# A three-round graph network with attention: sums in DRAM, spread statistics, wider pieces, a reordered attention loop

## The edit

- Sums in DRAM: in the dense stages of rounds one and three the store writes n (round three: n + x) alone, and GpSimd then adds z * (h - n) to it with an accumulating DMA. VectorE's last addition is dropped there. GpSimd's gathers are spread between these additions.
- Six rows in one piece: partition p of a dense pair holds six neighbouring rows (2304 bytes) instead of three of each unit.
- Spread statistics: destination statistics are taken tile by tile inside round one's dense stage, and the moments are made at once, one step per unit, instead of in five blocks.
- Attention: the edge features are multiplied into the queries in the backward loop; ScalarE adds the 1e-6; moments in two blocks, not five; projections lie in two banks instead of three, so that a bank is free for the turn back; the loop's order is new; rows are turned by a product with the identity instead of TensorE's transpose (the turn back stays a transpose).

```diff
-            return table[bass.ds(start, w * U), :].rearrange("(w p j) c -> p w (j c)", p=P, j=J)
+            return table[bass.ds(start, w * U), :].rearrange("(p w j) c -> p w (j c)", w=w, j=J)
...
-        all1 = Stage(DENSE_UNITS, [dense_rows(h1)], rows=dense_rows(x), norm=True)
+        all1 = Stage(DENSE_UNITS, [dense_rows(h1)], rows=dense_rows(x), norm=True, adds=True)
...
-        all3 = Stage(DENSE_UNITS, [dense_rows(out)], rows=dense_rows(h2), x_rows=dense_rows(x))
+        all3 = Stage(DENSE_UNITS, [dense_rows(out)], rows=dense_rows(h2), x_rows=dense_rows(x), adds=True)
...
                 def store(s, i, k):
-                    sp.wait_ge(blended, s.first + u + w)
+                    if not s.adds:
+                        sp.wait_ge(blended, s.first_blend + u + w)
+                    elif s.adds_x:
+                        sp.wait_ge(n_and_x, s.first_x + u + w)
+                    else:
+                        sp.wait_ge(n_ready, s.first + u + w)
...
+                def add_pair(s, u):
+                    w, k, turn_no = min(2, s.units - u), u % R, u // R
+                    slot = s.pair(k)
+                    pool.wait_ge(stored[slot], s.stores_before[slot] + s.stored_by * (turn_no + 1))
+                    pool.wait_ge(zdiff_done, s.first + u + w)
+                    for dest in s.dests:
+                        pool.dma_start(dest(u, w), pair_of(diff, s, k, w), accum_op=ALU.add).then_inc(added[slot], 16)
...
-                gather(dst_h, x, dst_safe, got_x_dst)
+                for p in range(all1.padded() // 2):
+                    gather_destinations(pool, min(EARLY_DST + 13 * p // 8, E_TILES), min(EARLY_DST + 13 * (p + 1) // 8, E_TILES))
+                    add_pair(all1, 2 * p)
...
-                gather(src_h, h2, src_row, got_h[1])
+                for p in range(all3.padded() // 2):
+                    gather(src_h, h2, src_row, got_h[1], range(min(7 * p // 4, E_TILES), min(7 * (p + 1) // 4, E_TILES)))
+                    add_pair(all3, 2 * p)
...
+                def destination_stats(i, k):
+                    t = R * (i - 1) + k
+                    dve.wait_ge(dst_got[k // J], 16 * J * i)
+                    made = nc.vector.bn_stats(edge_stats[:, bass.ds(E_TILES + t, 1)], dst_h[:, bass.ds(t, 1)])
...
                 def take_diff(s, i, k):
+                    if s.adds or s.after is not None and s.after.adds and R * i + k < R:
+                        wait(dve, added[s.pair(k)], s.adds_before[s.pair(k)] + 16 * s.adds * i)
...
                 def finish(s, i, k):
-                    if old is not None:
+                    if old is not None and not old[0].adds:
                         blend(*old)
...
-            projs = [st.enter_context(nc.psum_tensor(f"att_proj{k}", [P, J, 512], F32)) for k in range(2)]
+            projs = [st.enter_context(nc.psum_tensor(f"att_proj{k}", [P, 2, 512], F32)) for k in range(2)]
+            turn, sums, back = (st.enter_context(nc.psum_tensor(f"att_{n}", [P, 512], F32)) for n in ("turn", "sums", "back"))
...
-                        last = nc.tensor.transpose(turn[0:C, P * j:P * (j + 1)], hs[k % NORM_RING][:, j, :], ident[:])
+                        last = nc.tensor.matmul(turn[0:C, P * j:P * (j + 1)], hs[u % NORM_RING][:, j, :], ident[:], start=True, stop=True)
...
-                        last = nc.tensor.transpose((turn, sums)[n % 2][0:C, P * j:P * (j + 1)], hd[n % NORM_RING][:, j, :], ident[:])
+                        last = nc.tensor.matmul((turn, sums)[n % 2][0:C, P * j:P * (j + 1)], hd[n % NORM_RING][:, j, :], ident[:], start=True, stop=True)
...
-                        last = nc.tensor.transpose(sums[0:M_COLS, P * j:P * (j + 1)], msg[par][:, j, :], ident[:])
+                        last = nc.tensor.matmul(sums[0:M_COLS, P * j:P * (j + 1)], msg[u % 2][:, j, :], ident[:], start=True, stop=True)
...
-            BACK_BLOCK = 8
+            BACK_STARTS, BACK_ENDS = (0, 8), (8, EDGE_UNITS)
+            SRC_STARTS, SRC_ENDS = (0, 25), (25, EDGE_UNITS)
...
+                key_by_query(0)
+                scores(0)
+                for u in range(EDGE_UNITS):
+                    if u:
+                        carry(u - 1)
+                    messages(u)
+                    if u + 1 < EDGE_UNITS:
+                        key_by_query(u + 1)
+                        scores(u + 1)
+                    if u:
+                        mix_up(u - 1)
```

More of the change, by code:

```diff
@@ L48 @@
 RING = 8
+DST_RING = 4
 DEEP_RING = 12
@@ L169, in build @@
         src_got = [sem(f"src_got{k}") for k in range(RING)]
-        got_x_dst = sem("got_x_dst")
+        dst_got = [sem(f"dst_got{k}") for k in range(DST_RING)]
         got_h = [sem(f"got_h{i}") for i in range(ROUNDS - 1)]
@@ L193, in gather_sources, with gather_destinations @@
                                              ).then_inc(src_got[u % RING], 16)
-        EARLY_GATHERS = 9
+        def gather_destinations(pool, first, last):
+            for t in range(first, last):
+                u = t // J
+                if t % J == 0:
+                    wait(pool, dst_got[u % DST_RING], 16 * J * (u // DST_RING))
+                gather(dst_h, x, dst_safe, dst_got[u % DST_RING], (t,))
+        EARLY_GATHERS, EARLY_DST = 9, 18
         with phase() as st:
@@ L316, in invert_root @@
-            nc.vector.tensor_scalar(half, m[:, VAR].bitcast(I32), 1, None, ALU.arith_shift_right).then_inc(step, 1)
+            root_half(m, step)
             dve.wait_ge(step, done + 1)
[L318 to L325, removed]
@@ L493, in decode_ranks @@
                     nc.vector.tensor_tensor(src_row[:], rows_found[:], src_idx[:], ALU.add).then_inc(decoded, 1)
+                for u in range((DENSE_UNITS - 1 - STATS_LAG) // STATS_EVERY + 1, EDGE_UNITS):
+                    source_stats(dve, u)
                 decode_ranks()
@@ L539, in _, with __init__ @@
                 gather_sources(pool, EARLY_GATHERS, E_TILES)
+                gather_destinations(pool, 0, EARLY_DST)
         until_all1.close()
         class Stage:
[L547 to L548 removed]
+            def __init__(self, units, dests, rows=None, weight=None, x_rows=None, x_here=False, norm=False, adds=False):
+                self.units, self.dests, self.rows, self.weight, self.x_rows, self.x_here, self.norm, self.adds = units, dests, rows, weight, x_rows, x_here, norm, adds
                 self.edge, self.adds_x = weight is not None, x_here or x_rows is not None
                 self.stored_by = 16 * len(dests)
[L551 removed]
+                self.first = self.slot0 = self.first_edge = self.first_x = self.first_blend = 0
                 self.after = self.then = None
[L553 removed]
+                self.rows_here, self.marks_here, self.x_here_before, self.stores_before, self.adds_before = ([0] * PAIRS for _ in range(5))
             def pair(self, k):
@@ L577, in build @@
             q.first, q.slot0 = s.first + s.units, s.slot0 + s.padded()
+            q.first_blend = s.first_blend + s.units * (not s.adds)
             q.first_edge, q.first_x = s.first_edge + s.units * s.edge, s.first_x + s.units * s.adds_x
@@ L584, in build @@
                     there[slot] = here[slot] + each * used[n]
-        ALL_UNITS = end.first
+        ALL_BLENDS = end.first_blend
         def following(s, i, k, d):
@@ L629, in build @@
         SBUF_BIAS = 6
-        STATS_AHEAD, STATS_BLOCK = 12, 8
-        STATS_FROM = DENSE_UNITS - STATS_AHEAD
-        STATS_ENDS = [min((b + 1) * STATS_BLOCK, EDGE_UNITS) for b in range(-(-EDGE_UNITS // STATS_BLOCK))]
+        STATS_UNITS_EACH = R // J
+        STATS_TILE0, STATS_END = R, R + E_TILES
+        MOMENTS_AT = STATS_END
         EARLY_X1 = 3
@@ L920, in norm_unit @@
                         norm_dve_edges(s, i, k)
[L922 to L940, removed]
@@ new lines, in edge_moments_at @@
+                def edge_moments_at(u):
+                    m = edge_moment
+                    if u == MOMENTS_AT:
+                        dve.wait_ge(e_seen, EDGE_UNITS + 1)
+                        moment_sums(m, edge_stats, e_step)
+                    if u == MOMENTS_AT + 1:
+                        dve.wait_ge(e_step, 3)
+                        moment_squares(m, e_step)
+                    if u == MOMENTS_AT + 2:
+                        dve.wait_ge(e_step, 5)
+                        moment_variance(m, e_step)
+                    if u == MOMENTS_AT + 3:
+                        dve.wait_ge(e_step, 6)
+                        root_half(m, e_step)
+                    if u == MOMENTS_AT + 4:
+                        dve.wait_ge(e_step, 7)
+                        root_seed(m, e_step)
+                    if MOMENTS_AT + 5 <= u < MOMENTS_AT + 5 + 3 * NEWTON:
+                        n = u - MOMENTS_AT - 5
+                        dve.wait_ge(e_step, 8 + n)
+                        newton_step(m, n % 3, e_step)
+                    if u == MOMENTS_AT + 5 + 3 * NEWTON:
+                        dve.wait_ge(e_step, 8 + 3 * NEWTON)
```

(131 more changed lines are left out.)

259 lines of the change are left out of this document (113 added, 146 removed).

## The computation

```python
edge_index = stack([src, dst])                  # 12500 edges, sorted by dst; x is 50000 x 96 f32
h = maximum(layernorm(x), 0)
state = h
for i in range(3):                              # the GNN
    m = state @ weight[i]
    agg = segment_sum(m[src], dst, 50000)
    gi, gh = agg @ w_ih.T + b_ih, state @ w_hh.T + b_hh
    r, z = sigmoid(gi_r + gh_r), sigmoid(gi_z + gh_z)
    n = tanh(gi_n + r * gh_n)
    state = (1 - z) * n + z * state
x = x + state
h = maximum(layernorm(x), 0)
Q, K, V = h @ Wq + bq, h @ Wk + bk, h @ Wv + bv # 8 heads of 12
E = edge_attr @ We + be
score = exp(clip(sum over a head of (K[src] * Q[dst] / sqrt(12) * E), -5, 5))
x = x + segment_sum(V[src] * score, dst) / (segment_sum(score, dst) + 1e-6)
```

## The kernel as it stood

| stage | from, to us | units | us per unit |
|---|---|---|---|
| first pass over x | 15 to 168 | 131 | DMA share 1.03 (50 to 100 us) |
| round 1, dense | 178 to 443 | 131 | 2.0 |
| round 1, edges | 443 to 600 | 33 | 4.8 |
| round 2, dense | 600 to 838 | 131 | 1.8 |
| round 2, edges | 838 to 963 | 33 | 3.8 |
| round 3, dense | 963 to 1228 | 131 | 2.0 |
| round 3, edges | 1228 to 1369 | 33 | 4.3, with the drain |
| attention | 1369 to 1681 | 33 | 4.41 in the forward loop; a block of moments 3.8 us |

### Profiler output for the unedited kernel

How to read it: one execution, slowest core, us unless ns; L and a number is a source line. 1 busy time by engine, 2 the same in 40 slices (tenths; PEclk the granted TensorE clock), 3 DMA queues, 4 the chain that set the end, 5 groups by cost and what they waited for, 6 DMA issues and landing times. The chain is left out here.

```text
span 1681.2 us, 26583 instructions
## 1 busy us (share of the span) xinstructions
PE 1419.0 (84%) x6450; PEld 1057.7 (63%) x6450; DVE 1448.8 (86%) x3479; ACT 922.4 (55%) x1963; POOL 610.8 (36%) x603
## 2 busy tenths in 40 slices
PE   4997899999788899999999999999999926646773
PEld 2443666666566677777777776666667726644552
DVE  3778799999988889999987799999988857778885
ACT  1222888888766667777733466666633315533330
POOL 6770777100000017760000057740000017766665
PEclk9756899999999999999999999999999965566555
DMA  7995566544311146765543388887743225322220
GB/s 186 305 292 174 155 182 179 156 140 141 109 53 57 59 132 199 205 194 163 173 151 120 116 246 252 253 242 215 219 146 125 85 63 148 90 55 78 83 70 22
DMA packets 206309, 253.67 MB, mean 151 GB/s; under 512 B 24523, under 2 KB 182215, under 8 KB 206221
## 3 DMA queue, kind: packets, MB, share of 16 engines
q1 hardware_dynamic: 177747, 214.16, 42.2%
q0 software_dynamic: 19008, 28.24, 6.8%
q10 hardware_dynamic: 9466, 10.27, 2.1%
HBM read 171.18 MB, written 82.38 MB: 151 GB/s over the span
## 5 line engine op out<-in xcount | busy, mean ns | idle before, releaser
L810 PE MATMUL gates<-w_h,h_t 97*128 97x288 f32 x2952 | 852.3, 414 | 32.2 <-DVE n L966 31.6
L810 PEld LDWEIGHTS gates<-w_h,h_t 97*128 97x128 f32 x2952 | 525.6, 191 | 171.3 <-DVE n L966 62.3
L876 ACT ACTIVATE rz<-gates 128x576 f32<-128x576 f32 x492 | 317.9, 646 | 353.5 <-PE gates L814 184.2
L183 POOL DMA_INDIRECT src_h<-h_table,src_row x198 | 203.5, 1028 | 608.6 <-DMA h_table<-n 548.9
L966 DVE TENSOR_TENSOR n<-gates,rz 128x288 f32<-128x288 f32 x492 | 247.1, 502 | 85.9 <-ACT rz L876 79.9
L824 ACT ACTIVATE h_t<-turn 96x384 f32<-96x384 f32 x492 | 234.6, 477 | 28.9 <-PE turn L779 28.6
L779 PE MATMUL turn<-ident,rows_a 128*96 128x128 f32 x1083 | 179.8, 274 | 32.4 <-issue 32.2
L642 POOL DMA_INDIRECT src_h<-out,src_row x99 | 94.2, 951 | 293.3 <-DMA out<-dst_h 253.8
L999 DVE TENSOR_TENSOR diff<-rz,diff 128x576 f32<-128x576 f32 (+1 forms) x249 | 196.9, 791 | 0.0
L814 PE MATMUL gates<-w_f,agg_t 97*128 97x288 f32 x594 | 196.5, 413 | 0.0
L779 PEld LDWEIGHTS turn<-ident,rows_a 128*96 128x96 f32 x1083 | 127.1, 127 | 105.0 <-issue 56.7
(11 more groups left out here) (168 smaller groups left out, 1626.7 us busy)
## 6 DMA issues: line engine op xcount, KB each, us to landing
h_table<-n SPq DMA_DIRECT2D x162, 288.0 KB, 2.5
rows_a<-h_table SPq DMA_DIRECT2D x162, 288.0 KB
x_rows<-in_x SPq DMA_DIRECT2D x65, 288.0 KB
rows_a<-in_x SPq DMA_DIRECT2D x65, 288.0 KB
rows_b<-in_x SPq DMA_DIRECT2D x65, 288.0 KB
out<-n SPq DMA_DIRECT2D x65, 288.0 KB, 3.6
run_marks<-goes_on SPq DMA_DIRECT2D x48, 288.0 KB, 3.7
att_goes_on<-goes_on SPq DMA_DIRECT2D x33, 156.0 KB
```

Of the source, the lines that this page charges most:

```text
L183: nc.gpsimd.indirect_dma_start(dest[:, t], None, table, bass.IndirectOffsetOnAxis(ap=idx[:, t:t + 1], axis=0)).then_inc(done, 16)
L810: last = nc.tensor.matmul(gates[par][:, j, 0:G3], h_t[par][:, P * j:P * (j + 1)], w_h[:], start=True, stop=True)
L876: nc.scalar.activation(rz[:, s.slot(k)], gates[(s.first + k) % 2][:, :, C:G3], ACTF.Sigmoid).then_inc(rz_ready, 1)
```

## Expected

VectorE was taken to pace dense rounds one and three and attention, with TensorE and ScalarE floors at 1.8 us a unit. Savings 22 + 22 + 25 + 12 + 45 = 126 took 1682 to 1556, plus 6 for traffic 1562; range 1505 to 1635.

## On the chip

The kernel now needs 4.3% less time.

The changed kernel takes 1611.34 us, median of 4 runs (1609.2 to 1615.05), beside 1683.49 us for the kernel before (4 runs as well); the ratio is 0.9571, 95% interval 0.9532 to 0.9611. The profiled execution took 1615.05 us, its span is 1613.3 us.

What follows compares the result with a forecast made beforehand.

Steps and rivals of the forecast that it cites:

- the 6 us set aside for traffic: Whole kernel: 6 us added for the change's extra traffic, taking the forecast from 1556 to 1562 us.
- Round one, 22 us forecast: Round one's dense stage: dropping VectorE's last addition, 0.4 us a unit, leaves 1.85 us a unit and saves 22 us.
- Round three, 22 us forecast from a pace of 1.85 us: Round three's dense stage: the last addition leaves VectorE, the unit goes from 2.0 to 1.85 us, saving 22 us.
- The danger of DRAM traffic: Dense rounds one and three: DRAM additions make units 2.7 us, kernel near 1785 us; chance of slower by over 1%: 0.04.
- Round one's edge stage, 25 us forecast: Round one's edge stage: spreading 99 destination statistics and five blocks of moments over round one gives back 25 us.
- First pass, 12 us forecast from halved packets: First pass over x: DMA engines are saturated at share 1.03; six rows in one piece halve packets, saving 12 us.
- Attention, 45 us forecast: Attention's two loops: less VectorE work per unit and fewer blocks of moments together save 45 us.
- 0.48 us for each of 33 units: Attention's forward loop: edge product (0.43 us) and small addition (0.25) leave, splits by bank give back 0.2; 4.41 becomes 3.9.
- 23 for the moments: Attention: five blocks of moments, 3.8 us each, become two in both loops, 23 us less.
- The small addition (0.25 us) leaves the loop, so 3.9 us a unit: Attention's forward loop: with this addition and the edge product gone from VectorE, the unit falls from 4.41 to 3.9 us.
- The cap by GpSimd's scatters: Attention's forward loop: 99 scatters at 1.15 us plus a 0.3 gap, 144 us, limit how short it gets.
- The clock: Attention: products with the identity need more TensorE time unless its clock rises from the 0.52 to 0.6 granted.

## Afterwards

### Why the prediction was right in its direction and range, and high in its gain

The forecast was 1562 us with a range of 1505 to 1635; measured were 1611.34, 49 us slower than the forecast. The gain was put at 120 us and is 72. By the stages of the traces attention fell short by 43 us, the first pass by 12 and round three's dense stage by 9, while round one's two stages gave 7 us more than forecast and the 6 us set aside for traffic were counted on top; that the total still lies in the range is in part luck.

**The main cause of the gain is the last addition taken off VectorE in the dense stages of rounds one and three.** With that addition put back on VectorE, and all else as changed, the kernel took 1670.63 us instead of 1611.34: 59 of the 72 us go. By stages of the traces it is 37.9 us in round one (290.7 to 252.8) and 12.5 in round three (269.3 to 256.8), 50 in all; 3.7 more are the stretch before attention's first scan (35.4 to 39.1), and the rest is spread over the other stretches and lies within what single executions differ by. In round three the gain hangs on the wider pieces as well: with narrow pieces that stage takes 270.7 us even with the addition off VectorE.

- *Round one, 22 us forecast: VectorE's addition goes, and TensorE and ScalarE allow no more than 1.85 us a unit.* Right in mechanism: the stage fell from 277.8 to 252.8 us, 25.0, and TensorE is busy 98% and ScalarE 94% in it. That the size agrees is in part luck. The addition was worth 37.9 us, and 12.9 went back into the destination statistics, which the forecast didn't charge here; VectorE is still without a gap, at 1.90 us a unit.
- *Round three, 22 us forecast from a pace of 1.85 us.* Too much: 12.8, and 1.96 us a unit. The step that failed is "so 1.85 us a unit", which took the engines as the only floor. The danger of DRAM traffic was named, but only as the way to a slow kernel, and 6 us were set aside for it. A check was open from the rows of the kernel before: its stage moved some 63 MB (234 GB/s over 269.6 us), the additions bring 66 times 288 KB, 19.5 MB, and 131 units of 1.85 us are 242 us, so by this estimate the forecast needed some 340 GB/s, where the kernel before moved 301 at a DMA share of 1.03 in its first pass and at most 305 in any fortieth of its span. Transfers were the floor here: the DMA share is 1.07 at 325 GB/s, and with 7/8 of round three's added bytes left out the stage fell from 256.8 to 238.4 us, or 1.82 a unit. The Trainium skill, "DMA: Bandwidth & Descriptors", Specifications, gives about 358 GB/s of HBM for one core; the 325 GB/s measured over the saturated stretch lie under it, and so does the highest rate of any 5 us of it, 345 GB/s, so the trace doesn't contradict it.
- *Round one's edge stage, 25 us forecast.* 28.7 us: the stage went from 148.4 to 119.7, TensorE from 83% to 99% busy and its granted clock from 0.91 to 1.00. With the addition back on VectorE it is 120.5 us and with pieces of three rows 120.1, so neither of these made it; what is left of the change there is that the destination statistics and five blocks of moments are out of its way. The forecast left out that the statistics cost time where they went: 12.9 us of round one's dense stage, so that spreading them is worth 15 to 16 us net.
- *First pass, 12 us forecast from halved packets.* Wrong: nothing was gained there. The dense work starts at 180.2 us (178.8 before), and runs with the same first pass start it anywhere from 178.8 to 182.8. The step that failed is that a DMA share of 1.03 falls with the number of packets. From 50 to 100 us the share stayed at 1.03, and the rate was 311 GB/s (301 before), in other runs with the same first pass 299 to 306. Where the wider pieces did pay, the forecast had no term: with pieces of three rows again the kernel took 1630.76 us, 19 us more, of which 13.9 lie in round three's dense stage, where transfers set the pace. They are nearly all that round three gained: with narrow pieces that stage takes 270.7 us, and 269.3 when VectorE does the addition.
- *Attention, 45 us forecast.* The large miss, 43 of the 49 us: it went from 324.3 to 321.8 us. The forecast's own terms make only 39: 0.48 us for each of 33 units and 23 for the moments; nothing stands for the other 6. The forward loop did give 24.6 us (171.4 to 146.8), but only some 6 of them are the shorter unit, 0.20 us for each of 32. The other 18 go mostly with statistics and moments that left the loop: four units of the old loop held a block of moments and took 10.7 to 10.8 us instead of 4.41, one unit of the new one takes 7.8 instead of 4.21. Four things were missed.
  - The backward loop grew from 75.3 to 85.8 us. The forecast counted VectorE work taken out and the moments; it charged nothing for the edge product that moved into this loop (0.43 us a unit), and never asked when the loop's buffers come free. With that product there, a buffer is given back two units later, and the scans waited 25.4 us for broadcasts of the run marks (the row that tells a scan where the edges of one node end). With eight buffers instead of four the waits were gone, the loop took 62.2 us and the kernel 1593.8, with the product still in the loop; so the buffers were the price, and not the product's own time.
  - The statistics of 25 of 33 source units now stand between the loops (12.1 us of VectorE for 75 tiles, 3.9 for 24 before), 27.7 us there instead of 15.1. They were in the diff and not in the sum, and half of what the forward loop gave came back here.
  - "The small addition (0.25 us) leaves the loop, so 3.9 us a unit": the unit takes 4.21. The addition left VectorE, but on ScalarE it stood behind an exponential that waits for VectorE's clip, so VectorE waited 0.46 us in its place. With the addition put ahead of the exponential the unit took 3.66 us and the kernel 1602.1. So the shorter unit was there to be had, and the order on ScalarE held it back.
  - The cap by GpSimd's scatters was put at 144 us for 99, from a mean of 1.15 us and a gap of 0.3. That mean holds some scatters of up to 2.04 us; the median was 0.98 before as it is after, so with the gap 1.29 us each and 127 us for 99, and the cap was not what held the loop. It shows only once the loop is faster: then the stretch behind the last key-by-query product grew from 26.1 to 31.5 us.
- *The clock.* The forecast left open whether products with the identity would raise it. They do, from 0.50 to 0.76 in the backward loop and from 0.79 to 1.00 in the forward loop, between the two levels of 1.2 and 2.4 GHz. It bought nothing: with transposes again the forward loop's unit took 4.21 us as well, the backward loop 84.4 us (85.8), and the kernel 1607.08 us (ratio 0.9539, 0.9511 to 0.9568, beside 0.9571, 0.9532 to 0.9611). VectorE and the buffers set these loops' pace, not TensorE. The Trainium skill, "TensorE: Matmul & The Clock Gate", Part 4, says that transposes don't count as activity for the clock as matmuls do; these rows agree. They show beside it that the new loop, even with transposes, was granted 0.79, where the old one had 0.52.

### What to carry to other kernels

Before counting an operation moved off the pacing engine as a gain, write down what it waits for in its new place and which buffer its move holds longer: here two such waits, 0.46 us a unit on VectorE and 25.4 us in the backward loop, used up most of attention's gain. Work moved into DRAM is free only while transfers aren't the next limit; add its bytes to the stage's own first, and compare the rate that the forecast time would need with the highest that the trace shows (here some 340 GB/s needed, 305 at most seen before the change, 325 reached after it). Take an operation's price from its median, or from its distance to the next one, where a few long outliers pull the mean up. A higher granted clock is worth time only where TensorE is what the others wait for.

### What the runs showed of the hardware

- A mean DMA share of 1.0 isn't by itself a limit: round one's dense stage ran at a share of 1.01 (253 GB/s) with accumulating transfers and at 0.46 (144 GB/s) without them, and VectorE had no gap in either; round three's ran at 1.07 and 325 GB/s, and there transfers set the pace.
- Pieces of 2304 instead of 1152 bytes raised the rate of round three's saturated transfers from 305 to 325 GB/s, with 32485 packets in 200 us instead of 55229. In the first pass, at a share of 1.02 to 1.03, no difference beyond the spread of runs was seen (294 and 301 against 299 to 311 GB/s).
- An accumulating transfer of 288 KB from SBUF to DRAM took GpSimd 0.97 us to issue, about as much as an indirect gather (0.95 to 1.09 us), and landed after 6.2 to 7.3 us in busy stages; one of 36 KB, in a stage at a share of 0.95 and 282 GB/s, after 3.9.
